# Moving the in-place residual normalisation, the eviction of centred weights and the order of the late gathers in a fused attention and mixture-of-experts kernel

## The edit

ScalarE no longer normalises `xres` in routing; it does so in early attention, behind its work on each of the three sequences, for 5, 5 and 6 of the 16 sequences. The eviction of centred weights (`centred`) moves from the end of a routing step to the next step, behind Exp. GpSimd gathers sequences 4 to 15 one by one instead of in interleaved pairs, and waits for earlier gathers only where a buffer or an accumulation asks for it.

```diff
-            for pair_of in range(SEQS // 2):
+            together = [(0, 1), (2, 3)] + [(s,) for s in range(4, SEQS)]
+            for seqs in together:
...
-                if pair_of * 2 < EARLY:
-                    pool.wait_ge(fin_step, min(pair_of * 2 + 2, EARLY))
+                    pool.wait_ge(fin_step, EARLY)
                 for k in range(TOPK):
-                    for u in range(2):
-                        s = pair_of * 2 + u
+                    for s in seqs:
+                        u = s % 2
                         apart = s >= EARLY and k < APART
-                        if pair_of or k:
-                            pool.wait_ge(added[u], 16 * TPS * (pair_of * TOPK + k))
+                        if k and s < EARLY or s > 1 and not k:
+                            pool.wait_ge(added[u], 16 * TPS * (s // 2 * TOPK + k))
...
                 act.activation(ez[u][:, :, :], ex[u][:, :, :], ACT.Exp).then_inc(exp_ready, 1)
+                if not isinstance(s, int) or s > SLOTS:
+                    centred(s - (SLOTS + 1), GB[1 - u])
...
-                if g or not isinstance(s, int) or s >= SLOTS:
-                    centred(s - SLOTS, GB[u])
-                if after:
-                    act.wait_ge(norm_done, s + 2)
-                    norm(res_tile(s + 1), s + 1, NB, ONER)
...
-            act.wait_ge(norm_done, 1)
-            norm(res_tile(0), 0, NB, ONER)
...
                     sequence(s, s % 2, s > first, s < first + count - 1)
+                    for r in range(s * SEQS // EARLY, (s + 1) * SEQS // EARLY):
+                        norm(res_tile(r), r, NB, ONER)
...
-            for k in range(SEQS - SLOTS, NE // 2):
-                centred(k, GB[k % 2])
+            for k in range(SEQS - SLOTS - 1, NE // 2):
+                centred(k, GB[(k + SLOTS) % 2])
+            act.wait_ge(norm_done, SEQS)
```

More of the change, by code:

```diff
@@ L448, in _ @@
                         ).then_inc(scattered[g][j % 2], 16)
-            for pair_of in range(SEQS // 2):
-                g = pair_of // (GSEQ // 2)
-                if pair_of % (GSEQ // 2) == 0:
+            together = [(0, 1), (2, 3)] + [(s,) for s in range(4, SEQS)]
+            for seqs in together:
+                g = seqs[0] // GSEQ
+                if seqs[0] % GSEQ == 0:
                     for b in range(2):
@@ L455, in _ @@
                     pool.wait_ge(gidx_ready, g + 1)
-                if pair_of == 0:
+                if seqs[0] == 0:
                     for h in range(GROUPS):
```

## The computation

```python
xn = layernorm(x)                        # x: 16 sequences x 512 x 128, f32
# causal linear attention, 16 heads of 8: q, k = elu + 1
attn = linear_attention(xn, W_qkv, W_out)
# 32 experts, top 4, hidden 128
t = xn * rsqrt(mean(xn * xn) + EPS) * norm_scale
vals, idx = top_k(t @ gate_w.T + gate_b, 4)
w = softmax(vals)                        # combine[token, idx] = w
out = sum over chosen e of combine * (swiglu(t @ w1[e].T + b1[e]) @ w2[e].T + b2[e])
return x + attn + (xn + out)
```

## The kernel as it stood

| | |
|---|---|
| measured, median of 3 | 839.31 us (837.64 to 840.01) |
| profiled execution, own time | 842.94 us |
| its span | 841.1 us |
| busy, PE / DVE / ACT / POOL | 669.5 / 693.0 / 371.5 / 589.6 us |
| L445, 256 scatters on POOL | 256.7 us busy, 1003 ns each, 118.9 us idle before |
| L476, 100 accumulating gathers | 160.3 us busy, 1603 ns each |
| L472, 96 gathers into `W`, 60 into `xr` | 109.5 and 62.9 us busy |
| seven normalisations in a row (ACT `xn` L490, in the chain at 18.30) | 2.79 us |
| last accumulating DMA in the chain of work | lands 3.21 us after 806.44 |
| DVE busy in 650 to 700, 700 to 750, 750 to 800 | 47.44, 47.48, 48.25 us |
| DVE busy in 800 to 841 | 24.79 us |

### Profiler output for the unedited kernel

How to read it: one execution, slowest core, us unless ns; L and a number is a source line. 1 busy time by engine, 2 the same in 40 slices (tenths; PEclk the granted TensorE clock), 3 DMA queues, 4 the chain that set the end, 5 groups by cost and what they waited for, 6 DMA issues and landing times.

```text
span 841.1 us, 18318 instructions
## 1 busy us (share of the span) xinstructions
PE 669.5 (80%) x4346; PEld 549.0 (65%) x4346; DVE 693.0 (82%) x2009; ACT 371.5 (44%) x1035; POOL 589.6 (70%) x516
## 2 busy tenths in 40 slices
PE   0425654658988899999699999979999999989975
PEld 0414433426767899999689899946666676666654
DVE  5886786848875898999489899859999999999965
ACT  2747667631104677777477777731112112221100
POOL 0177777777777777660688888787877878788760
PEclk9999999999996999999799999999999999999987
DMA  8722234355322777775688888642332323223220
GB/s 274 293 94 99 106 116 146 138 172 166 119 85 82 223 235 237 229 233 171 148 207 206 205 211 213 214 107 73 70 72 69 68 75 62 75 69 69 73 32 25
DMA packets 111453, 116.89 MB, mean 139 GB/s; under 512 B 16400, under 2 KB 93168, under 8 KB 111280
## 3 DMA queue, kind: packets, MB, share of 16 engines
q1 hardware_dynamic: 79728, 78.62, 30.2%
q0 software_dynamic: 31680, 37.78, 18.1%
HBM read 59.52 MB, written 56.82 MB: 138 GB/s over the span
## 4 chain that ended last, share of the span: by engine, by line
POOL 38%; PE 24%; issue 14%; DVE 8%; ACT 5%; DMA 5%; SPq 2%; ACTq 1%; DVEq 0%; POOLq 0%
POOL xres L476 18%; POOL W L472 13%; POOL xr L472 7%; PE kvb L697 3%; PE kvb L761 3%; PE bank L761 3%; PE ob L770 3%; DMA xin<-expert_rows 2%; PE kvb L690 2%; ACT xn L490 2%; PE bank L752 2%; DVE es L1273 1%; PE bank L681 1%; DVE es L1280 1%; ACT xres L490 1%
## 5 line engine op out<-in xcount | busy, mean ns | idle before, releaser
L445 POOL DMA_INDIRECT expert_rows<-xr,sidx x256 | 256.7, 1003 | 118.9 <-issue 81.0
L476 POOL DMA_INDIRECT xres<-expert_out,gidx x100 | 160.3, 1603 | 58.8 <-issue 30.2
L472 POOL DMA_INDIRECT W<-expert_out,gidx x96 | 109.5, 1140 | 29.5 <-issue 29.5
L580 ACT ACTIVATE es<-ob,xin 128x128 f32<-128x128 f32 x320 | 99.7, 363 | 66.8 <-PE ob L770 63.4
L824 PE MATMUL bank<-es,cst 128*128 128x512 f32 x192 | 100.9, 621 | 17.4 <-DVE es L1256 17.4
L1202 DVE COPY es<-W 128x384 f32 x320 | 105.8, 371 | 8.1 <-issue 5.4
L761 PE MATMUL kvb<-es 128*128 128x128 f32 x640 | 100.9, 281 | 0.3
L770 PE MATMUL ob<-es 128*128 128x128 f32 x640 | 98.8, 277 | 0.8 <-DVE es L1218 0.8
L761 PE MATMUL bank<-es 128*128 128x128 f32 x640 | 98.9, 278 | 0.0
L1210 DVE TENSOR_SCALAR es<-bank 128x256 f32<-128x256 f32 x160 | 66.9, 418 | 31.9 <-PE bank L761 29.7
L1273 DVE TENSOR_TENSOR es<-bank,es 128x512 f32<-128x512 f32 x128 | 85.9, 680 | 3.5 <-PE bank L824 3.4
(11 more groups left out here) (161 smaller groups left out, 1293.0 us busy)
## 6 DMA issues: line engine op xcount, KB each, us to landing
xin<-expert_rows SPq DMA_DIRECT2D x320, 80.0 KB
expert_out<-es SPq DMA_DIRECT2D x40, 512.0 KB
W<-weights SPq DMA_DIRECT2D x1, 6144.0 KB, 18.7
expert_rows<-zeros SPq DMA_DIRECT2D x66, 80.0 KB, 18.0
spill<-xc SPq DMA_DIRECT2D x16, 320.0 KB, 2.2
expert_rows<-xr,sidx POOLq DMA_INDIRECT x256, 2.3
xc<-spill SPq DMA_DIRECT2D x16, 256.0 KB, 3.1
out<-xres SPq DMA_DIRECT2D x16, 256.0 KB, 3.3
```

The lines of the kernel that those rows point to most:

```text
L445: pool.indirect_dma_start(out=xs[g][:, :], out_offset=bass.IndirectOffsetOnAxis(ap=sidx[:, n:n + 1], axis=0), in_=row(s * TPS + t, 0, ROW) ...
L472: pool.indirect_dma_start(out=kept(s, k, s >= GSEQ)[:, t * E:(t + 1) * E], out_offset=None, in_=yd[g][:, :], in_offset=where).then_inc(add ...
L476: pool.indirect_dma_start(out=xres[:, (s * TPS + t) * E:(s * TPS + t + 1) * E], out_offset=None, in_=yd[g][:, :], in_offset=where, compute ...
L580: m = act.activation(yo[q][:, h * E:(h + 1) * E], YB[q % 2][:, h * E:(h + 1) * E], ACT.Copy, scale=xin[q][:, ds(es[h] + (h * ROW + E), 1)])
```

## Timing with the edit

Change in run time: -2.9%.

The changed kernel takes 814.75 us (median of 4 runs, 812.70 to 820.15), the kernel before 839.66 us in the same series: a ratio of 0.971, with a 95% interval of 0.9649 to 0.977. The profiled execution took 816.72 us, its span is 814.9 us. In the series of the experiments one of the four executions of the kernel with only the normalisation moved took 848.04 us at a granted clock of 0.854, apart from all others, and its ratio leaves that execution out.

What follows compares the result with a forecast made beforehand. Different engines were taken to bound the kernel in turn, ScalarE's chain in routing and VectorE in late attention. Terms of -19 + 1 - 7 = -25 us on 839.3 gave a forecast of 815 us, range 805 to 827.

Steps and rivals of the forecast that it cites:

- The new step: Routing: with ScalarE's two pieces off the path, one step falls from 8.82 to about 7.1 us; 19 us over about 11 steps.
- VectorE's work: Routing step: what is left behind, choosing experts at 5.28 us plus ranking the sequence before, about 1.8 us by estimate.
- The gate's wait for the later eviction: Routing: a VectorE round trip keeps steps at 8.8 us; with early-attention and gather delays, about 843 us; slower 0.03.
- The scatters: Before the second expert group: GpSimd's scatters, over at about 376, stay ahead of its start at about 402 less 19; small margin.
- Early attention: 20 normalisations, 8.0 us, just fit twice into ScalarE's 8.92 us idle time ahead of its query copy; 1 us delay allowed.
- Late attention: VectorE's one 7.0 us wait, for sequence 14's gathers, goes entirely; those of 15, over at about 819, are needed near 825.
- The sum: Whole kernel: routing -19, early attention +1 and late attention -7 give -25 us on 839.3.

## Afterwards

### Why the prediction held in its sum, and where its steps failed

The forecast was 815 us in a range of 805 to 827; measured were 814.75 us, 0.971 of the time before. Two of its steps missed and others made up for them.

**The main cause.** The kernel is faster mainly because a routing step fell from 8.8 to 6.7 us. ScalarE's eviction of the centred weights and its four in-place normalisations had stood between TensorE's centring matmul and the next transposes; off that path, routing hands over to attention at 162.95 instead of 183.54 us, 20.6 us earlier. VectorE shows the same from its side. In nearly every step it had to wait for ScalarE's Exp, which came behind those pieces. These are its waits for Exp (`ez`) and for the gate in routing, before (20 to 183.5 us) and after (20 to 163 us), as us in total, times, longest us:

```profile
DVE s L1086 <- ACT ez L522: 25.4, 15, 2.5
DVE gate L1056 <- PE kvb L690: 3.6, 9, 1.9
...
DVE gate L1054 <- PE kvb L688: 5.6, 9, 1.9
DVE s L1084 <- ACT ez L522: 2.1, 3, 1.5
```

With only these two ScalarE parts changed the kernel took 0.9796 of the time before, 17 us less (interval 12 to 22). One by one they do not add up: the normalisation moved alone gave a step of 7.2 us and 15.5 us of gain, the eviction moved alone 7.2 us and 14.5 us. The three gains cannot be told apart by their intervals. Either piece takes most of the idle time out of the loop: of VectorE's 25.4 us of waiting for Exp 8.6 us are left when the normalisation alone is moved, and 2.9 us when the eviction alone is, beside 8.0 us of waiting for the gate. What the second piece would add is cut off by the scatters: in all these kernels the second group of experts starts 5.7 to 5.8 us after the last scatter was issued. The rest of the gain is the order of the gathers, 4.8 us by itself; 17 and 4.8 make 21.8 us, against about 24 us by the ratio of the whole change, within the intervals.

**The new step.** The forecast said 7.1 us, set by VectorE, and 19 us in all. The mechanism holds: in two steps of the changed kernel (up to 119.04 us) VectorE waits only 0.74 and 0.45 us, for the gate. The size was off by 0.4 us a step. The term that was too large is VectorE's work, put at 5.28 + 1.8 = 7.08 us: from the gate to the last combine weights it takes 118.59 - 112.24 = 6.35 us for both sequences (timeline of DVE, changed kernel):

```profile
112.24 0.73 DVE L1054 SCALAR_TENSOR_TENSOR gate<-kvb,sc,gateb 128x32 f32<-128x32 f32 x4 [0.74 <-PE kvb L688]
...
118.31 0.28 DVE L1099 TENSOR_TENSOR comb<-comb,s 128x128 f32<-128x128 f32 x1
119.04 0.72 DVE L1054 SCALAR_TENSOR_TENSOR gate<-kvb,sc,gateb 128x32 f32<-128x32 f32 x4 [0.45 <-PE kvb L688]
```

The gate's wait for the later eviction, which was named as the way to a slower kernel, is real but small: TensorE waited 15.6 us for it over 12 steps, while VectorE's wait for the gate grew only from 3.6 to 5.6 us.

**The scatters, the step that failed.** The forecast had GpSimd's scatters over at 376 us, ahead of a second expert group at about 402 - 19 = 383, and called the margin small. It was negative. TensorE finished the first group at 370.6 and stood idle for 14.88 us until the last scatter, issued at 379.65, had landed. Before, the last scatter had been issued 30 us ahead of the second group (timelines of POOL and PE, kernel before):

```profile
375.08 0.96 POOL L445 DMA_INDIRECT expert_rows<-xr,sidx  x1 [0.30 <-issue]
...
405.31 0.66 PE L752 MATMUL bank<-cst,xin 128*128 128x128 f32 x2 [4.92 <-issue]
```

That the scatters would not move forward was right: GpSimd issues them one after another from the first ready rows on, 256 times, in 337.0 us from first to last issue before and in 342.8 us after. Three things were missed. The second group needs the last scatter landed and its rows loaded, not only issued: 5.8 us from 379.65 to 385.45. The last issue came 4.6 us later than before (379.65 against 375.08), since the 256 scatters held GpSimd for 262.1 instead of 256.7 us; why is not shown. And the stages ahead gained 30 us in these two executions, not 18, so without the scatters the group would have started at about 370.6 + 4.9 = 375.5 us and not at 383.

With 32 of the 256 scatters left out of the changed kernel the second group started at 376.61 us behind 5.01 us of idle time, and the kernel took 807.64 us; left out of the kernel before, they changed nothing (ratio 0.9991). So about 9 us of what routing and the stages behind it gave are lost in this wait.

**Early attention.** The forecast allowed 1 us of delay for the 40 normalisations that had to fit into gaps of 8.92 us. They took 7.80 us each 20, and the query copy behind them was 0.37 us late. That the stage became 77.4 - 72.5 = 4.9 us shorter is, as far as the runs show, not the change's doing. The lengths go with the granted clock of TensorE, not with the place of the normalisations: with them in early attention but the gathers in pairs the stage took 77.3 us at a granted clock of 0.85, with them left in routing and only the eviction moved it took 72.7 us at 0.92, and in the kernel before with 32 scatters left out, whose ScalarE is unchanged, 72.6 us at 0.92. The window of each (columns: us, busy us and instructions of PE, PEld, DVE, ACT, POOL, then granted clock, DMA share, GB/s); first the kernel with both ScalarE parts:

```profile
161.20:238.50 77.30, 66.37 (x333) 49.99 (x333) 54.74 (x99) 36.35 (x85) 58.98 (x56) 0.85 0.38 120
```

then the one with only the eviction moved, and the kernel before with 32 scatters left out:

```profile
166.00:238.70 72.70, 61.55 (x334) 45.49 (x334) 54.41 (x99) 11.76 (x22) 56.01 (x51) 0.92 0.39 122
183.70:256.30 72.60, 61.51 (x334) 45.44 (x334) 54.44 (x99) 11.75 (x21) 56.76 (x50) 0.92 0.38 120
```

The kernel before had 77.4 us at 0.88, the changed one 72.5 us at 0.93. Most of this gain was swallowed anyway by the wait for the scatters: the run at 0.85 waited 8.63 us there, the changed kernel 14.88.

**Late attention.** The forecast took all 7.0 us of the one wait for gathers. With the order of the gathers alone changed, the wait is gone entirely, and 4.8 us of time with it (ratio 0.9942). The stage from the second group's last transposes to the end took 293.0 to 295.4 us in the three profiles with the new order and 298.3 to 300.6 us in the five with pairs. In the full change 1.94 us come back as a wait for the gathers of sequence 15. They were said to be over 6 us before they are needed; they landed at 802.02 and were wanted at 800.1. The margin had two faults. The time at which they are needed was read behind the wait that was to go (timelines of POOL and DVE, kernel before):

```profile
814.25 1.54 POOL L476 DMA_INDIRECT xres<-expert_out,gidx  x1 [0.30 <-issue]
...
809.67 0.69 DVE L1321 TENSOR_TENSOR xres<-xres,W 128x512 f32<-128x512 f32 x1 [6.97 <-DMA xres<-expert_out,gidx]
...
827.60 2.13 DVE L1321 TENSOR_TENSOR xres<-xres,W 128x512 f32<-128x512 f32 x3
```

VectorE took them up at 827.60, and without the 6.97 us of waiting that is 820.6. With their landing at about 817.5 (last issue at 814.25, 3.2 us to land) the margin was 3 us and not 6. And GpSimd did not keep up with VectorE. VectorE wanted them 20.5 us earlier (800.1 against 820.6), but the gathers, held by the scatters, started 21.7 us earlier (382.89) and then took 798.79 - 382.89 = 415.9 us from first to last issue, against 409.6 us before and 814.03 - 402.11 = 411.9 us with the order alone changed; they landed only 15.5 us earlier. Why they took longer is not shown.

**The sum.** Forecast: -25. By the marks of the two profiles: -19.9 up to the second group (29.8 gained, 9.9 lost again at the scatters), -2.4 in it, -3.9 behind it (-7.0 + 1.9 for gathers, and 1.2 of the rest). That the two agree so closely is partly luck: the scatters cut off nearly what the shorter step and the profiled executions had added. For the 29.8 us hold more than the change. 20.6 are routing; 4.9 are early attention, which goes with the granted clock; and 4.3 are the first group, 139.5 us in the profile of the kernel before and 135.2 us in the changed one. That group took 136.2 us with the order of the gathers alone changed and 136.9 us in the kernel before with 32 scatters left out, so most of the 4.3 us belongs to that one execution. With routing as before the second group started at 405.31, 402.81 and 398.16 us in three kernels; against them the changed kernel's 385.45 is 13 to 20 us earlier. The second group itself took 134.1 to 137.4 us in all eight profiles, with no order in it, and the 2.4 us are of that size.

All 512 indirect DMAs here are issued by GpSimd, and an earlier end of routing did not shorten the queue of scatters. The Trainium skill, in "DMA: Bandwidth & Descriptors", section "Issuing engine by pattern", names GpSimd as the engine for indirect DMAs; the trace agrees. The Trainium skill, in "DMA: Bandwidth & Descriptors", section "Anatomy of one DMA — SWDGE (gpsimd) path", puts most of the fixed cost of a DMA, about 2.0 us, into its completion and calls descriptor generation "small, variable". The landing is near that, at 2.28 us behind the last scatter. But what set the end of the queue was GpSimd's own time, 1.02 us for each scatter and 0.3 us between two, 256 times over, and there the measurement decides.

### What to carry to other kernels

An engine that works through a fixed queue does not move when the stages around it get shorter: before counting a gain in full, compare the end of that queue with the new start of whoever waits for it, with all the earlier gains taken off, and call the difference a cap. When a loop between two engines is the bound, ask what stands between two dependent instructions and not how busy the engine is: moving either of two pieces out took 1.6 of the 2.1 us off a step. Where two sequences share an interleaved queue, the first is ready nearly as late as the last; one by one sets it free, which gave 4.8 us here. And a margin is to be read with the wait that the change removes already taken off. Before two profiles are subtracted stage by stage, it pays to look at the same stage in other executions: here some 8 of the 30 us between the two were not the change's.

### What the runs showed that was not expected

In the shorter step the store of the spilled rows comes into the loop. ScalarE's wait for it before it overwrites `xc` was 3.5 us once before the change; now (waits, changed kernel: us in total, times, longest us):

```profile
ACT xc L507 <- DMA spill<-xc: 18.8, 13, 6.4
PE kvb L688 <- ACT W L512: 15.6, 12, 2.5
```

The second row is probably its consequence in part, since ScalarE does the eviction only behind that copy. A still shorter step would then have to take this DMA out of the way; no run tests it.

The granted clock of early attention differs between kernels that have the same program text there: 0.88 in the kernel before, 0.92 in the same kernel with 32 scatters left out. TensorE was busy for 66.4 us of it at 0.85 to 0.88 and for 61.5 us at 0.92, with the same instructions. That goes with up to 5 us of early attention, as much as the order of the gathers gives. In routing the clock cost nothing that shows: from 142 to 150 us of the changed kernel the granted clock was 0.50, the level of 1.2 GHz, and in the kernel before it was 1.00, the level of 2.4 GHz, through all of routing, and the centring matmuls took 1061 ns at either.
